# Delta rule: products of keys and queries with decays one stage ahead, routed rows scattered one a turn, gate splits in two turns

### What is the reference?

```python
xn = _layernorm(x, axis=-1)
s = _L0_attn_ref(xn, ...)          # the delta rule, below
g = _silu(_L0_ffn_ref(xn, ...))    # router, 8 experts
x = x + s * g

def step(Sst, inp):                # one token, all heads
    q_t, k_t, v_t, g_t, b_t = inp
    Sst = Sst * jnp.exp(g_t)[..., None, None]
    kv = jnp.einsum('bhkv,bhk->bhv', Sst, k_t)
    delta = (v_t - kv) * b_t[..., None]
    Sst = Sst + k_t[..., None] * delta[..., None, :]
    o = jnp.einsum('bhkv,bhk->bhv', Sst, q_t)
```

### What was edited?

`state_pool`: `kg` and `qd` become a function `grow(m)`. In the second turn of chunk `m`, `grow(m + 1)` is called if the solve of chunk `m + 1` has been given out through its last step by then (`solved_through`); otherwise it is called in the first turn of chunk `m + 1`, as before, ahead of `scd`. `state_sp` gives out the fetch of the next chunk's `st_eg` in the first of the chunk's turns instead of the third.

`router_pool`: a `yield` after each scatter instead of after four, but for the last batch. The scaled rows go into the tile of `x` of the same batch (`M.nx = G.x`) and are scattered from there, instead of in place in `xn_tok`. So the next batch's normalization waits for the store and the transposes of `xn_tok` (`xn_stored`, `tr`) and no longer for the landing of the scatters (`xn_put`), and the load of a later `x` into that tile waits for `xn_put`: in `project_sp` it is moved from the point before the gates of batch b to the point before the second half of that batch's projections, some four chunks later (it loads batch b + 1).

`project_pool`: the splits of `g` and of `b` stand in two turns, two apart, instead of in one; each begins with a wait for all scatters given out until then (`xn_put.now()`).

```diff
@@ project_dve
-                    dve.wait_ge(G.xn_put.sem, 16 * 2 * CH * b)
+                    dve.wait_ge(G.xn_stored.sem, 16 * b)
+                    dve.wait_ge(*G.pe.at(b - 1, "tr"))
@@ project_pool
+            def split(x, src, dst):
+                if G.xn_put.n:
+                    pool.wait_ge(*G.xn_put.now())
                 pool.tensor_copy(dst[:, :], src[:, :]).then_inc(sig(x + "hi"), 1)
...
+            pool.wait_ge(*G.act.at(b, "eg"))
+            pool.wait_ge(*G.dve.at(b, "gb"))
...
+            split("g", G.g, G.g3[b % 2])
             yield
             go.take()
             go.gates = b
             yield
+            split("b", G.b, G.b3[b % 2])
@@ project_sp
+        elif 0 < b < NB - 1:
+            assert go.routed >= b - 1
+            sp.wait_ge(G.xn_put.sem, 16 * 2 * CH * b)
+            sp.dma_start(G.x[(b + 1) % 2][:, :, :], ins["x"][b + 1].rearrange("(c p) h -> p c h", p=P)).then_inc(*G.x_in[(b + 1) % 2].up())
@@ state_pool
+    for m in range(NM):
+        b, c, i, t0, s0 = chunk_of(m)
+        while not solved_through(go, m):
+            yield
+        if grown < m:
+            grow(m)
+            grown = m
+        next_in = m + 1 < NM and go.gates >= (m + 1) // NCHUNK
         if c < NCHUNK - 1:
...
             pool.tensor_tensor(V.scd[:, :, :], V.s[m % 2][:, :, :], cd, ALU.mult).then_inc(V.pool.give(m, "scd"), 1)
         yield
+        if next_in and solved_through(go, m + 1):
+            grow(m + 1)
+            grown = m + 1
         yield
         go.chained = m
         yield
@@ state_sp
-        yield
-        yield
-        if m + 1 < NM and (m + 1) % NCHUNK:
+        next_in = m + 1 < NM and go.gates >= (m + 1) // NCHUNK
+        if next_in:
             fetch(m + 1)
+        yield
+        yield
         go.chained = m
         yield
@@ router_dve
-        dve.wait_ge(G.xn_stored.sem, 16 * (b + 1))
-        dve.wait_ge(*G.pe.at(b, "tr"))
-        dve.tensor_tensor(G.xn_tok[:, :, :], G.xn_tok[:, :, :], rs.to_broadcast([P, CH, H]), ALU.mult).then_inc(sig("nx"), 1)
+        dve.tensor_tensor(M.nx[b % 2][:, :, :], G.xn_tok[:, :, :], rs.to_broadcast([P, CH, H]), ALU.mult).then_inc(sig("nx"), 1)
@@ router_pool
-                                        in_=G.xn_tok[:, c, :], in_offset=None).then_inc(*G.xn_put.up())
-            yield
+                                        in_=M.nx[b % 2][:, c, :], in_offset=None).then_inc(*G.xn_put.up())
+                if b < NB - 1 or c == CH - 1:
+                    yield
```

More of the change, by code:

```diff
@@ L658, in project_pool @@
                 pool.wait_ge(*was(x + "lo"))
+            pool.wait_ge(*G.act.at(b, "eg"))
+            pool.wait_ge(*G.dve.at(b, "gb"))
+            if b >= 2:
+                for t in T:
+                    pool.wait_ge(*t.pe.at(NCHUNK * (b - 1) // 2 - 1, "eo"))
+            split("g", G.g, G.g3[b % 2])
             yield
@@ L677, in project_sp @@
         if hf % 2 == 0:
[L678 to L682, removed]
+            for n in (0, 1) if b == 0 else ():
+                sp.dma_start(G.x[n % 2][:, :, :], ins["x"][n].rearrange("(c p) h -> p c h", p=P)).then_inc(*G.x_in[n % 2].up())
             yield
@@ L1028, in state_pool, with by_key, grow @@
     pool = C.nc.gpsimd
-    for m in range(NM):
+    grown = -1
+    def by_key(a):
+        return a[:, :, :].rearrange("p (g j) t -> p g j t", j=2)
+    def grow(m):
         b, c, i, t0, s0 = chunk_of(m)
-        while not solved_through(go, m):
-            yield
-        def by_key(a):
-            return a[:, :, :].rearrange("p (g j) t -> p g j t", j=2)
         def of_key(a):
@@ L1078, in state_sp @@
             fetch(0)
+        next_in = m + 1 < NM and go.gates >= (m + 1) // NCHUNK
+        if next_in:
+            fetch(m + 1)
         yield
         yield
-        if m + 1 < NM and (m + 1) % NCHUNK:
-            fetch(m + 1)
         go.chained = m
         yield
-        if m + 1 < NM and (m + 1) % NCHUNK == 0:
+        if m + 1 < NM and not next_in:
             while go.gates < (m + 1) // NCHUNK:
@@ L1225, in __init__ @@
         self.xn_dram = xn_dram
+        self.nx = G.x
         self.rs = sb("rs", [P, CH])
@@ L1261, in router_sp @@
         sp.dma_start(M.xn_dram[b].rearrange("(c p) h -> p c h", p=P), G.xn_tok[:, :, :]).then_inc(*G.xn_stored.up())
-        for _ in range(6):
+        for _ in range(13):
             yield
@@ L1453, in plan_dve @@
     dve.wait_ge(G.xn_put.sem, 16 * 2 * NT)
+    dve.wait_ge(G.xn_stored.sem, 16 * NB)
+    dve.wait_ge(*G.pe.at(NB - 1, "tr"))
     dve.tensor_tensor(M.count[:, :], M.base[:, NT, :], M.base[:, 0, :], ALU.subtract).then_inc(sig("count"), 1)
```

### What does the profiler show before the change?

The page is one execution under the profiler, slowest core; times in us unless marked ns, Lnnn a source line. Parts: engine busy times, 40 slices in busy tenths (PEclk is TensorE's granted clock), DMA queues, the critical chain, the costliest instruction groups (busy, mean ns, idle before and its releaser), DMA issues. The chain is left out here.

```text
span 4701.6 us, 133275 instructions
## 1 busy us (share of the span) xinstructions
PE 3809.9 (81%) x60410; PEld 2933.3 (62%) x60410; DVE 2623.9 (56%) x4402; ACT 1833.6 (39%) x2937; POOL 1183.0 (25%) x1148
## 2 busy tenths in 40 slices
PE   5888888888888888888889999924777888777855
PEld 4777777777777787777878888822333334333424
DVE  5345354453544535445325555544877888888743
ACT  2333333234232333323326666522444454444422
POOL 2221322312213123131234555361000000000063
PEclk7999999899998999989999999956888898988878
DMA  5341010000000000000025444311212211221214
GB/s 192 122 138 57 14 30 13 23 20 12 22 17 17 11 12 19 7 17 11 14 92 171 150 162 151 125 48 41 55 45 55 64 54 51 55 59 50 59 37 130
DMA packets 206516, 284.72 MB, mean 61 GB/s; under 512 B 86712, under 2 KB 148416, under 8 KB 199808
## 3 DMA queue, kind: packets, MB, share of 16 engines
q1 hardware_dynamic: 136160, 111.25, 8.8%
q0 software_dynamic: 24016, 107.80, 7.0%
q10 hardware_dynamic: 45776, 57.15, 3.6%
HBM read 215.59 MB, written 72.61 MB: 61 GB/s over the span
## 5 line engine op out<-in xcount | busy, mean ns | idle before, releaser
L869 DVE TENSOR_TENSOR sd_z<-psum,sd_z 128x512 f32<-128x512 f32 x320 | 219.0, 688 | 414.4 <-PE psum L737 414.4
L2765 PE MATMUL psum<-ss_h,ident 128*128 128x512 f32 x512 | 300.9, 718 | 21.8 <-DVE ss_h L2880 21.4
L2874 DVE TENSOR_TENSOR_SCAN ss_h<-ss_da,ss_h 128x1024 f32<-128x1024 f32 x128 | 294.8, 2303 | 3.5 <-ACT ss_da L2814 3.0
L916 POOL TENSOR_TENSOR sd_z<-id,s_up 128x512 f32<-128x512 f32 x64 | 81.3, 1271 | 848.3 <-DVE s_up L875 847.7
L1783 PE MATMUL psum<-e_h,e_mid_w 128*128 128x256 f32 x1248 | 283.9, 381 | 2.0 <-DMA e_mid_w<-table_mid,r_table_i 2.0
L2522 POOL TENSOR_TENSOR at_qs<-at_q,slot_of 128x512 f32<-128x512 f32 x32 | 44.5, 1399 | 952.8 <-ACT at_q L2392 708.0
L1783 PEld LDWEIGHTS psum<-e_h,e_mid_w 128*128 128x128 f32 x1248 | 238.7, 191 | 34.6 <-issue 2.4
L737 PE MATMUL psum<-sd_z,s_do 64*64 64x64 f32 x6144 | 225.2, 229 | 27.6 <-ACT s_do L818 26.8
L737 PE MATMUL psum<-s_low,s_up 64*64 64x64 f32 x6144 | 224.2, 225 | 27.8 <-DVE sd_z L869 22.2
L737 PEld LDWEIGHTS psum<-sd_z,s_do 64*64 64x64 f32 x6144 | 207.2, 143 | 62.6 <-issue 33.5
L2435 ACT ACTIVATE x_tok<-psum 128x512 f32<-128x512 f32 x320 | 165.2, 603 | 195.7 <-PE psum L2360 195.5
(11 more groups left out here) (472 smaller groups left out, 9915.5 us busy)
## 6 DMA issues: line engine op xcount, KB each, us to landing
ss_rows<-bc_scratch SPq DMA_DIRECT2D x128, 512.0 KB, 4.8
answered<-ce_zeros ACTq DMA_DIRECT2D x19, 1024.0 KB, 5.2
routed<-ce_zeros ACTq DMA_DIRECT2D x16, 1024.0 KB, 9.3
st_eg<-gate_scratch SPq DMA_DIRECT2D x128, 128.0 KB, 5.3
table_mid<-in_t_mid ACTq DMA_DIRECT2D x4, 1536.0 KB, 7.7
m_w<-in_m_w ACTq DMA_DIRECT2D x16, 256.0 KB, 7.4
table_down<-in_t_down ACTq DMA_DIRECT2D x1, 2560.0 KB, 12.2
g_x<-in_x SPq DMA_DIRECT2D x8, 256.0 KB, 6.0
```

Of the source, the lines that this page charges most:

```text
L869: dve.tensor_tensor(d.z[:, :, :], bank[:, :].rearrange("p (a t) -> p a t", a=NP), d.z[:, :, :], ALU.add).then_inc(T.dve.give(r, name), 1)
L916: pool.tensor_tensor(D[m % 3].z[:, :, :], w["id64"][:, :].unsqueeze(1).to_broadcast([P, NP, C64]), T.up[:, :, :], ALU.subtract).then_inc(T ...
L2765: t = pe.matmul((b5, b6)[m][:, :], w["ident"][:, :], Z.h_of(b, n)[:, m, :], start=False, stop=(n == DS - 1), skip_group_check=True)
L2874: dve.tensor_tensor_scan(flat, flat2(Z.da[n % 2][:, :, :]), flat, 0.0, ALU.mult, ALU.add).then_inc(Z.dve.give(b, f"s{n}"), 1)
```

### How long did it take before?

| | us |
|---|---|
| median of 3 runs | 4683.19 |
| lowest, highest | 4669.66, 4691.1 |
| the profiled execution, whole | 4703.35 |
| its span, first to last instruction | 4701.6 |

### Did it help?

Faster: a run takes 1.4% less time than it did.

The changed kernel takes 4623.7 us (median of four runs, 4618.5 to 4623.8), the kernel before, run beside it once more, 4684.2: a ratio of 0.9856, with a 95% interval of 0.9837 to 0.9876. 4622 was forecast. The profiled execution of the changed kernel is as long as its median (4623.72), that of before was 20 us above its own, so the two traces differ by 79.6 us where the medians differ by 60.5.

A forecast was written before the change was run, and what follows sets the result against it. TensorE's 81.4 us of waits for `kg` were taken as the most to win, with what hangs on them; 7.57 + 2.5 - 1.26 = 8.8 us a batch, 61.7 over 7, from 4683.2 gave 4622 us, range 4593 to 4651.

The forecast's parts named there:

- The turns: Count of POOL's turns: six scatters move behind chunk 3's `kg`; only chunk 1's products come ahead, worth nothing.
- Chunk 3: TensorE's wait for chunk 3's `kg` shrinks from 8.39 to 0.82 us, 7.57 us a batch in 7 batches.
- Chunk 4: Last scatter, between `hn1` and chunk 4's `kg`, lengthens TensorE's wait from 2.06 to 3.3 us, costing 1.26 a batch.
- The sum of the waits: TensorE's waits for `kg` in the changed trace: 7 x (0.8 + 3.3) + 8.4 = 37 us.
- The clock: TensorE's slow stretch behind chunk 3's stall goes: 2.5 us a stall.
- the first rival: Everything shifts and TensorE's clock falls elsewhere: up to 29 us over seven batches; part of the forecast's 79%, its spread.
- What was cost at nothing: Splits, their wait for scatters' landing, loads of x, SP's fetches and normalization: all hidden, 0 us.
- POOL against VectorE: Rival: scatters beside VectorE's work delay the solve's additions, 5.8 us a batch, giving 4674 us; chance 9%.

The follow-up runs named there:

- all but the scatters: Kernel before with the changed `state_pool`, `state_sp` and `project_pool`, its eight scatters left in two turns: 4684.7 us, ratio 0.9983.
- products ahead for every chunk: Next chunk's products made in each chunk's second turn, solve given out or not: kernel before with this 4580.4 us (0.9766), changed kernel with this 4586.1 us (0.9783).
- half the lateness: Changed kernel with chunk 3's `kg` computed three times more in batches 0 to 6: 4673.9 us, ratio 0.9964.
- `kg` made late by work: Changed kernel with chunk 3's `kg` computed six times more in batches 0 to 6: 4685.7 us, ratio 1.0.
- splits together: Changed kernel with both splits of the gates in one turn again: 4622.1 us, ratio 0.9864.
- the scatters' part alone: Changed kernel with `state_pool` and `state_sp` put back and the splits in one turn: 4634.7 us, ratio 0.9879.
- the last two scatters together: Changed kernel with a batch's last two scatters in one turn, ahead of `hn1`: 4617.5 us, ratio 0.9851.

### Why was the prediction right?

**The turns.** The count said that two scatters stay ahead of chunk 3's `kg`, one comes between `hn1` and chunk 4's, and that of the products only chunk 1's are made ahead. The trace after shows all three (chunk 1's `kg` begins at 976.1 us in batch 3, 1.0 us behind the start of chunk 0's `scd`), and the run of all but the scatters shows no gain from the third. The pair of kernels with products ahead for every chunk shows what the condition gives away: some 33 to 43 us (4619 to 4624 against 4580 to 4586).

**Chunk 3.** 0.82 us of wait was worked out, 0.81 was measured, in batches 1 to 6, and none in batch 0, which the sum had taken as the others. Batch 7 keeps 8.4. **Chunk 4**: 3.3 was worked out, 3.13 measured; the scatter costs its 1.01 us and 0.19 around it, and `kg` behind it takes 1.27 instead of 1.44. The sum of the waits, 37 us, was measured at 35.2: 46.2 us fewer than before.

**The clock.** 2.5 us a stall, 17.5 in all, were put in. The fall behind chunk 3 went, as the stretch at 1.00 shows, and the run with half the lateness confirms its price. In the profiled pair the same matmuls take 24.2 us less, and a later fall has a part in that: in batch 3 before, the stretch from 20.5 us after the start of chunk 3's `x` has a mean clock of 0.76, and the same stretch after has 1.00. The chain is some 2.5 us further on there after the change, and before's line holds a wait of 1.65 us that the other has not, so the work in the two is near the same and not the very same. Before and after:

```profile
1148.00:1155.00 7.00, 5.68 (x116) 5.20 (x118) 1.81 (x5) 2.18 (x6) 0.00 (x0) 0.76 0.01 2
```

```profile
1104.80:1111.80 7.00, 7.00 (x195) 6.27 (x196) 1.38 (x2) 2.98 (x5) 0.00 (x0) 1.00 0.02 5
```

This later fall comes and goes. In batches 0 to 6 it stands in five before and in one after, but in all seven with all but the scatters, in two with `kg` made late by work, and in three of the changed kernel run again. TensorE's busy time in the stage varies with it. First the run of all but the scatters, then the changed kernel again, to be held against the two lines at the head of the result:

```profile
137.50:2407.00 2269.50, 1969.05 (x48103) 1742.54 (x48104) 1040.56 (x2047) 767.17 (x1218) 579.41 (x527) 0.93 0.10 28
137.70:2338.60 2200.90, 1947.13 (x48101) 1723.74 (x48102) 1046.98 (x2047) 767.20 (x1218) 578.92 (x527) 0.94 0.10 29
```

With the long wait it is 1972 us (before), 1969 (all but the scatters) and 1955 (`kg` made late by work), with the short one 1948 (after), 1947 (again), 1941 (splits together) and 1956 (the scatters' part alone): 1965 and 1948 in the mean, 17 us apart, and single pairs lie anywhere from 2 us the other way to 31 apart. The medians agree: less 46.2 us of waits, the 60.5 us of the first chip leave 14 us for the clock, the 70.5 of the second 24. So the 17.5 us put in were of the right size as far as can be told here, and that the first median came within 2 us of the forecast is in part luck. This coming and going of falls is the spread that the first rival allowed for.

**What was cost at nothing.** The splits: no difference in the run with both together. The wait for landings: the first split is released by ScalarE in the rows after, and the latest of 64 landings took 5.0 us, far from the 10 that would have made it count. The loads of x, the fetches, normalization: no wait of TensorE's that was not there before is on its list.

**POOL against VectorE.** In the changed kernel the rival's mechanism is hardly seen in the scatters. Of the six that now stand apart, four take 1.01 us with 0.15 us of issue ahead of them, where one in the row took 0.96 with 0.30; one, right behind another, takes 0.96 still; and one takes 1.47, beside VectorE's work on the gates:

```profile
L1450 POOL DMA_INDIRECT routed<-g_x,r_slot x64: 954/1007/1466, 209.0 to 2243.2; - x64
...
DMA to landing us min/median/max: 2.2/2.3/5.0
```

The solve's additions, for which TensorE waits, keep their median of 691 ns. The Trainium skill's page SBUF — State Buffer, section on the two separate sides, gives 3.1 us for a DMA of GpSimd's beside a copy of VectorE's, and 0.62 for the same alone. Landings did grow later: 25 of the 64 take over 2.5 us, 6 before, and no wait of TensorE's comes of it. But 2.5 us more than the least, 2.2, is reached by the latest alone (5.0 us; before, the latest took 4.4), and on POOL's queue the slowest of batch 3 took 0.5 us more than one in a row, so the trace doesn't show the scatters stretched by that size as a rule.

### What carries over to other kernels?

Look for the instruction that the bottleneck engine waits for, and read what stands ahead of it in its own engine's queue: here eight indirect DMAs of 1.26 us each stood ahead of one product of 1.27, and moving the DMAs back took most of the wait away, moving the product forward all of it. Moving the product was worth about 40 us more: it also ended the 35.2 us of waits that the change leaves, 8.4 at chunk 3 of the last batch, whose scatters it had not spread, 21.9 at chunk 4 and 4.9 at chunk 3 of the others; the rest is clock. A condition that guards work made ahead should ask for what the work reads, and not for the readiness of everything else in the next step. Price a wait of TensorE with the slow stretch behind it: 0.8 us of waiting at chunk 3 cost 0.8, while 4.8 and 8.4 each cost 2.5 more. The length of the wait alone doesn't tell the price: behind chunk 4's wait of 2.06 us the clock fell in six of seven batches before, and in three of seven in the run with the last two scatters together.

### What did the runs show of the hardware?

VectorE and POOL hold each other up, and which of them is stretched, and by how much, changed when POOL came 1.2 us later. Before, where POOL's `kg`, `qd` and `scd` of chunk 4 ran beside the gates, each of four gate instructions was stretched, two of them in the earlier trace rows, and POOL's three took 1.44, 1.44 and 1.49 us. The other two gate instructions before, in batch 3, with 0.42 and 0.69 us in batch 0:

```profile
1171.36 1.48 DVE L570 TENSOR_SCALAR g_b<-g_b 96x512 f32<-96x512 f32 x1
1172.87 1.64 DVE L572 TENSOR_TENSOR g_b<-g_b,g_tb 96x512 f32<-96x512 f32 x1
```

After the change the last scatter puts POOL's three products 1.2 us later against the gates, and one instruction takes nearly all of the delay. VectorE in batch 3, start and duration:

```profile
1123.18 1.37 DVE L569 TENSOR_SCALAR g_a<-g_a,neg_exp_a 96x512 f32<-96x512 f32 x1
1124.48 0.41 DVE L571 TENSOR_SCALAR g_b<-g_b 96x512 f32<-96x512 f32 x1
1124.93 4.58 DVE L573 TENSOR_TENSOR g_b<-g_b,g_tb 96x512 f32<-96x512 f32 x1
1129.43 1.21 DVE L577 TENSOR_TENSOR_SCAN g_g<-reset,g_a 96x512 f32<-96x512 f32 x1
```

The first, beside `hn1`, is stretched as before; the second and the last are as short as in batch 0. The subtraction of line 573, 0.69 us in batch 0, takes 4.58 us in each of the seven batches after it, and ends here 0.6 us after `scd`, the last of POOL's three; the products take 1.27, 1.27 and 1.03, no longer than when they are alone. In the run with the last two scatters together, where `kg` again follows `hn1` at once, `kg` and `qd` take 1.44 us each as before. The Trainium skill, page SBUF — State Buffer, section on who interferes with whom, says that a VectorE instruction with two inputs in SBUF contends with a GpSimd instruction that reads SBUF, and that the order of issue decides who waits. The trace agrees that the two contend, and shows the wait running over three POOL instructions in a row, 3.9 us. On the order it does not bear the page out: by its rows the subtraction began 0.54 us ahead of `kg`, while the last scatter was still on POOL, and was held up all the same; why is open. TensorE's list of waits has no new entry for it.

In the two kernels with products ahead for every chunk such a hold reaches TensorE, once, in the last batch. A short VectorE instruction of the router, 0.28 us in the kernel before, begins 0.3 us ahead of `scd`, `z0`, `kg` and `qd`, which POOL runs one behind another after the scatters. It takes 5.05 us and ends with the last of them; an addition of the solve is queued behind it, and TensorE waits for that. The kernel before with products ahead, VectorE and TensorE:

```profile
2205.89 5.05 DVE L1420 TENSOR_SCALAR r_weight<-r_weight 128x32 f32<-128x32 f32 x1
```

```profile
2212.28 1.01 PE L737 MATMUL psum<-s_do,s_da 64*64 64x64 f32 x14 [4.98 <-DVE sd_z L869]
```
